# Perceiver layer: key blocks of ten, seven times twelve, and four tiles, with the projections ordered anew

**Trace summary.** One profiled execution on the slowest core, in us unless ns is written; L12 is line 12 of the kernel. 1 busy time (PEld: TensorE's weight loads), 2 busy tenths in 40 slices (PEclk: granted clock), 3 DMA queues, 4 the chain that ended last, 5 costly groups with the idle time before them and its releaser, 6 DMA issues.

```text
span 968.3 us, 33889 instructions
## 1 busy us (share of the span) xinstructions
PE 928.8 (96%) x14373; PEld 665.2 (69%) x14375; DVE 757.6 (78%) x2022; ACT 581.6 (60%) x1556; POOL 214.0 (22%) x157
## 2 busy tenths in 40 slices
PE   4999999999999999999999999999999999688998
PEld 3777776777777777777777777777776665344886
DVE  6577677778777877787778777877789999856995
ACT  4365556665666566656665666666666665534874
POOL 3112212221122112311231123112211110101797
PEclk9999999999999999999999999999999999599999
DMA  9211111021112111211121112111111101593691
GB/s 222 95 46 46 30 52 46 19 62 45 46 43 38 46 45 46 35 46 46 45 35 45 46 48 33 46 46 54 27 46 46 19 8 28 195 329 128 202 356 40
DMA packets 85671, 69.57 MB, mean 72 GB/s; under 512 B 55424, under 2 KB 75792, under 8 KB 82064
## 3 DMA queue, kind: packets, MB, share of 16 engines
q1 hardware_dynamic: 85136, 67.41, 23.6%
q10 hardware_dynamic: 384, 0.00, 0.0%
HBM read 67.14 MB, written 0.26 MB: 70 GB/s over the span
## 4 chain that ended last, share of the span: by engine, by line
PE 76%; DVE 12%; POOL 5%; issue 3%; ACT 1%; DMA 1%; SPq 1%; POOLq 0%; DVEq 0%; ACTq 0%
PE bank_k L460 15%; PE bank_v L455 15%; PE bank_k L455 11%; PE bank_v L460 9%; PE bank_o L513 9%; PE bank_s L487 8%; POOL expert_lo L946 4%; DVE probT L1000 4%; DVE prob L989 3%; PE bank_s L700 2%; PE bank_t L487 1%; DMA wq_nat<-in_wq 1%; PE bank_t L479 1%; ACT prob L773 1%; PE bank_s L479 1%
## 5 line engine op out<-in xcount | busy, mean ns | idle before, releaser
L773 ACT ACTIVATE prob<-prob,neg_max 128x384 f32<-128x384 f32 (+2 forms) x576 | 330.1, 576 | 260.0 <-DVE neg_max L1016 260.0
L989 DVE CUSTOM_DVE_ANT_0 prob<-bank_s,mask_sb,neg_max 128x384 f32<-128x384 f32 (+2 forms) x288 | 155.9, 579 | 148.8 <-PE bank_t L487 113.9
L905 POOL TENSOR_TENSOR c_lo<-raw,c_hi 128x512 fp32r<-128x512 f32 (+1 forms) x96 | 123.1, 1287 | 539.7 <-ACT c_hi L739 539.7
L1000 DVE STREAM_TRANSPOSE probT<-prob 128x1536 f32<-128x1536 f32 (+2 forms) x144 | 234.5, 1628 | 4.1 <-ACT prob L773 1.9
L989 DVE CUSTOM_DVE_ANT_0 prob<-bank_t,mask_sb,neg_max 128x384 f32<-128x384 f32 (+2 forms) x288 | 155.1, 576 | 0.0
L513 PEld LDWEIGHTS bank_o<-probT,v_ring 128*32 128x32 f32 x6272 | 94.9, 112 | 47.8 <-issue 35.6
L487 PE MATMUL bank_s<-k_ring,q_sb 32*32 32x384 f32 (+1 forms) x2048 | 112.7, 483 | 6.0 <-DVE nm_raw L989 5.9
L487 PE MATMUL bank_t<-k_ring,q_sb 32*32 32x384 f32 (+1 forms) x2048 | 116.0, 485 | 0.0
L513 PE MATMUL bank_o<-probT,v_ring 128*32 128x64 f32 x6272 | 106.6, 224 | 6.6 <-DVE probT L1000 6.6
L773 ACT ACTIVATION_READ_ACCUMULATOR prob<-prob,neg_max 128x1 f32 x576 | 109.0, 189 | 0.0
L455 PE MATMUL bank_v<-c_hi,wk_hi 128*128 128x512 f32 (+1 forms) x228 | 92.7, 407 | 0.4 <-DVE wk_lo L1082 0.4
(11 more groups left out here) (234 smaller groups left out, 1454.9 us busy)
## 6 DMA issues: line engine op xcount, KB each, us to landing
raw<-in_ctx_rest SPq DMA_DIRECT2D x24, 1024.0 KB, 4.9
expert<-in_wg SPq DMA_DIRECT2D x16, 512.0 KB, 5.4
expert<-in_wu SPq DMA_DIRECT2D x16, 512.0 KB, 6.4
expert<-in_wd SPq DMA_DIRECT2D x16, 512.0 KB, 7.3
mask_sb<-in_mask SPq DMA_DIRECT2D x112, 48.0 KB, 2.2
wk_nat<-in_wkT SPq DMA_DIRECT2D x4, 256.0 KB, 5.9
wv_nat<-in_wvT SPq DMA_DIRECT2D x1, 1024.0 KB, 8.4
wq_nat<-in_wq SPq DMA_DIRECT2D x4, 256.0 KB, 9.6
```

The costliest lines, as they stand in the source:

```text
L773: nc.scalar.activation(held, held, ACT.Exp, bias=neg_max[s % 2][:, n:n + 1], scale=-1.0, accum_out=row_sum[s % 2][:, n:n + 1]).then_inc(pr ...
L905: nc.gpsimd.tensor_tensor(c_lo[c % 2][:, cc, 0:w], raw[c % 2][:, cc, 0:w], c_hi[c % 2][:, cc, 0:w].bitcast(F32), ALU.subtract)\
L989: nc.vector.tensor_tensor_reduce(out=prob[u % PROB_SLOTS][:, r, 0:w], in0=ps_head[r][:, 0:w], in1=mask_sb[:, t, 0:w], scale=-1.0, scalar=n ...
L1000: nc.vector.transpose(probT[p % 2][:, :, 0:tiles_of(s), Q * (u % 2):Q * (u % 2 + 1)], prob[u % PROB_SLOTS][:, :, 0:cols_of(s)] .rearrange( ...
```

**Timings so far.**

- time, median of 3 runs: 970.44 us (969.68 to 970.66)
- the profiled execution's own time: 970.76 us
- its span: 968.3 us
- PE busy: 928.8 us (96%), 14373 matmuls
- DVE busy: 757.6 us (78%)
- ACT busy: 581.6 us (60%)
- POOL busy: 214.0 us (22%)

**Computes.**

```python
def _L0_xattn_ref(x, cond, mask, wq, bq, wk, bk, wv, bv, wo, bo):
    q = _w8a8_linear(x, wq, bq).reshape(B, N, H, D).transpose(0, 2, 1, 3)     # N = 128
    k = (cond @ wk.T + bk).reshape(B, L, H, D).transpose(0, 2, 1, 3)          # L = 12544
    v = (cond @ wv.T + bv).reshape(B, L, H, D).transpose(0, 2, 1, 3)
    scores = jnp.einsum('bhnd,bhld->bhnl', q, k) * inv_sqrt_d + mask[:, None]
    attn = jax.nn.softmax(scores, axis=-1)
    o = jnp.einsum('bhnl,bhld->bhnd', attn, v)
    return _w8a8_linear(o.transpose(0, 2, 1, 3).reshape(B, N, C), wo, bo)

x = x + _L0_xattn_ref(_layernorm(x), ctx_2048, mask, ...)
x = x + _L0_attn_ref(_layernorm(x), ...)      # gated linear attention
x = x + _L0_ffn_ref(_layernorm(x), ...)       # 16 experts, top 2
```

**Patch.** The blocks hold ten, seven times twelve, and four tiles. Every block but the last takes three chunks; the last has chunk 24 alone. The keys of the first block lie so in the ring that one matmul reads all ten tiles. In the last long block all value groups come before the key parts 1 to 3 of its second and third chunks. Fifteen groups instead of nine come before the first pair of units, and 180 instead of 173 before the last long block. The high halves of chunk 24 are made in two pairs of the last long block, two parts in each. The load of chunk 2 stands ahead of that of `wo`.

```diff
--- before.py
+++ after.py
@@ -54,15 +54,16 @@
 EXPERT_SLOTS = 7
 
 
-RING = {(0, 0): (0, 1), (0, 1): (2, 1), (0, 2): (4, 1), (0, 3): (6, 1),
-        (1, 0): (8, 1), (1, 1): (0, 2), (1, 2): (1, 5), (1, 3): (3, 2),
-        (2, 0): (4, 2), (2, 1): (9, 1), (2, 2): (2, 3), (2, 3): (0, 3),
-        (3, 0): (9, 1), (3, 1): (1, 1), (3, 2): (4, 1), (3, 3): (7, 1),
-        (4, 0): (0, 4), (4, 1): (1, 4), (4, 2): (2, 4), (4, 3): (3, 4),
-        (5, 0): (1, 1), (5, 1): (5, 1), (5, 2): (9, 1), (5, 3): (0, 4),
-        (6, 0): (7, 2), (6, 1): (2, 1), (6, 2): (6, 2), (6, 3): (1, 4),
-        (7, 0): (3, 1), (7, 1): (2, 4), (7, 2): (7, 1), (7, 3): (0, 1),
-        (8, 0): (3, 1), (8, 1): (5, 1), (8, 2): (0, 1), (8, 3): (2, 1)}
+
+RING = {(0, 0): (0, 1), (0, 1): (3, 1), (0, 2): (6, 1), (0, 3): (9, 1),
+        (1, 0): (0, 1), (1, 1): (3, 3), (1, 2): (4, 3), (1, 3): (5, 3),
+        (2, 0): (0, 1), (2, 1): (3, 1), (2, 2): (6, 1), (2, 3): (9, 1),
+        (3, 0): (0, 1), (3, 1): (3, 3), (3, 2): (4, 3), (3, 3): (5, 3),
+        (4, 0): (0, 1), (4, 1): (3, 1), (4, 2): (6, 1), (4, 3): (9, 1),
+        (5, 0): (0, 1), (5, 1): (3, 3), (5, 2): (4, 3), (5, 3): (5, 3),
+        (6, 0): (0, 1), (6, 1): (3, 1), (6, 2): (6, 1), (6, 3): (9, 1),
+        (7, 0): (0, 1), (7, 1): (3, 3), (7, 2): (4, 3), (7, 3): (5, 3),
+        (8, 0): (0, 1), (8, 1): (0, 1), (8, 2): (1, 1), (8, 3): (0, 1)}
 
 
 def width_of(c):
@@ -76,11 +77,11 @@
 
 
 def chunks_of(s):
-    return (0, 1) if s == 0 else (23, 24) if s == BLOCKS - 1 else (3 * s - 1, 3 * s, 3 * s + 1)
+    return (24,) if s == BLOCKS - 1 else (3 * s, 3 * s + 1, 3 * s + 2)
 
 
 def block_of(c):
-    return 0 if c < 2 else min((c + 1) // 3, BLOCKS - 1)
+    return c // 3
 
 
 def cols_of(s):
@@ -97,14 +98,15 @@
 
 
 
-GROUPS = [(0, k) for k in range(6)] + [(1, k) for k in (0, 1, 4, 5, 6, 7, 2, 3)]
-for _s in range(1, BLOCKS - 1):
+GROUPS = [(0, k) for k in range(6)] + [(1, k) for k in (0, 4, 5, 6, 7, 1, 2, 3)] + [(2, k) for k in (0, 1, 4, 5, 6, 7, 2, 3)]
+for _s in range(1, BLOCKS - 2):
     _a, _b, _c = chunks_of(_s)
     GROUPS += [(_a, k) for k in range(8)] + [(_b, k) for k in (0, 1, 4, 5, 6)] + [(_c, 0), (_b, 7)]\
         + [(_c, 1), (_b, 2), (_b, 3)] + [(_c, k) for k in (4, 5, 6, 7, 2, 3)]
-_a, _b = chunks_of(BLOCKS - 1)
-GROUPS += [(_a, k) for k in (0, 1, 4, 5, 6, 7)] + [(_b, k) for k in (0, 1, 4, 5, 6, 7)]\
-    + [(_a, 2), (_b, 2), (_a, 3), (_b, 3)]
+_a, _b, _c = chunks_of(BLOCKS - 2)
+GROUPS += [(_a, k) for k in range(8)] + [(_b, k) for k in (0, 4, 5, 6, 7)] + [(_c, k) for k in (0, 4, 5, 6, 7)]\
+    + [(_b, 1), (_c, 1), (_b, 2), (_b, 3), (_c, 2), (_c, 3)]
+GROUPS += [(NB - 1, k) for k in (0, 4, 5, 6, 7, 1, 2, 3)]
 PLACE = {g: n for n, g in enumerate(GROUPS)}
 ALL_GROUPS = len(GROUPS)
 
@@ -115,10 +117,14 @@
 
 
 SPLITS = {}
-for _c in range(2, NB):
+for _c in range(2, NB - 1):
     for _k in range(CC):
-        _late = block_of(_c) < BLOCKS - 1 and _c == chunks_of(block_of(_c))[-1]
+        _late = _c == chunks_of(block_of(_c))[-1]
         SPLITS.setdefault(first_group(_c) - (4, 3, 2, 2)[_k] if _late else first_group(_c) - 5 + _k, []).append((_c, _k))
+
+
+
+LAST_SPLITS = {ALL_PAIRS - PAIRS - 4: (0, 1), ALL_PAIRS - PAIRS - 3: (2, 3)}
 
 
 def groups_through(c):
@@ -138,12 +144,12 @@
 
     s, q = p // PAIRS, p % PAIRS
     if s == 0:
-        return 9 + (5 * q + 1) // 2
+        return 15 + (11 * q + 2) // 4
     if s < BLOCKS - 2:
-        return 29 + 24 * (s - 1) + 3 * q
+        return 37 + 24 * (s - 1) + 3 * q
     if s == BLOCKS - 2:
-        return 173 + (0, 3, 6, 8, 10, 12, 14, 16)[q]
-    return 190 + (0, 2, 4, 5, 6, 7, 8, 8)[q]
+        return 180 + (0, 3, 6, 8, 9, 10, 10, 12)[q]
+    return 194 + (0, 1, 2, 3, 3, 4, 4, 4)[q]
 
 
 def piece_of(c, g):
@@ -402,6 +408,7 @@
             for i in range(NI):
                 sp.dma_start(sel[Q * i:Q * (i + 1), :, :], eye[0:Q, 0:Q].unsqueeze(1).to_broadcast([Q, NI, Q]))\
                   .then_inc(sel_landed, 16)
+            load_ctx(2)
             sp.dma_start(wo_nat[:, :, :], wo).then_inc(wo_landed, 16)
             for s in range(1, BLOCKS):
                 for c in chunks_of(s):
@@ -472,16 +479,15 @@
                     rows = slice(D * r, D * (r + 1))
                     for i in range(NI):
                         to = ps_head[r][Q * i:Q * (i + 1), :]
+                        first, step = RING[(s, g)]
+                        n = len(chunks)
                         if s == 0:
-                            for c, off in ((0, 0), (1, width_of(0))):
-                                n = width_of(c) // Q
-                                keys = k_ring[rows, piece_of(c, g), 0:P * n].rearrange("p (j k) -> p j k", j=n)
-                                mm = nc.tensor.matmul(to[:, off:off + Q * n].rearrange("p (j a) -> p j a", j=n),
-                                                      q_sb[rows, g, Q * t:Q * (t + 1)], keys[:, :, Q * i:Q * (i + 1)],
-                                                      start=True, stop=True, tile_position=(D * r, Q * i))
+                            keys = k_ring[rows, first:first + n, :].rearrange("p n k -> p (n k)")[:, KB - KB0:n * KB]\
+                                .rearrange("p (j k) -> p j k", k=P)
+                            mm = nc.tensor.matmul(to[:, 0:cols_of(0)].rearrange("p (j a) -> p j a", a=Q),
+                                                  q_sb[rows, g, Q * t:Q * (t + 1)], keys[:, :, Q * i:Q * (i + 1)],
+                                                  start=True, stop=True, tile_position=(D * r, Q * i))
                         else:
-                            first, step = RING[(s, g)]
-                            n = len(chunks)
                             keys = k_ring[rows, first:first + step * (n - 1) + 1:step, :]\
                                 .rearrange("p n (j k) -> p n j k", k=P)
                             mm = nc.tensor.matmul(to[:, 0:P * n].rearrange("p (n j a) -> p n j a", n=n, a=Q),
@@ -552,8 +558,9 @@
                     mm = nc.tensor.matmul(bank["t0"][:, g * T:(g + 1) * T], wqT[:, c, g * P:(g + 1) * P],
                                           xqT[:, c, :], start=(c == 0), stop=(c == CC - 1))
             mm.then_inc(q_made, 1)
-            project(8, 0)
-            project(8, 1)
+            for n in range(8, groups_at(0)):
+                project(n, 0)
+                project(n, 1)
             pe.wait_ge(q_ready, 1)
 
             for p in range(ALL_PAIRS):
@@ -746,7 +753,7 @@
                     w = NI * width_of(c)
                     if piece_free_after(c, k) > 0:
                         act.wait_ge(scored, HEADS * piece_free_after(c, k))
-                    nc.scalar.activation(k_ring[:, piece_of(c, k), 0:w], ps_group[n % 2][:, 0:w], ACT.Identity,
+                    nc.scalar.activation(k_ring[:, piece_of(c, k), KB - w:KB], ps_group[n % 2][:, 0:w], ACT.Identity,
                                          bias=bk_c[:, k:k + 1]).then_inc(kept, 1)
                 else:
                     tile = tiles_before(c) + k - G
@@ -827,6 +834,8 @@
                 exponentials(2 * p, (2, 3))
                 for n in todo[2:]:
                     evict_and_split(n)
+                for cc in LAST_SPLITS.get(p, ()):
+                    split(NB - 1, cc)
                 if p == WO_STEP + 4:
                     act.wait_ge(wo_turned, 1)
                     nc.scalar.activation(woT[:, 0:2, :].rearrange("p c o -> p (c o)"), bank["a"][:, :].bitcast(BF16),
```

**After the run.** New time over old: 1.0156, so slower.

The changed kernel took 985.77 us (median of four runs, 984.97 to 987.53), the kernel before 970.06 us (median of four): 1.0156 times as long, with a 95% interval of 1.014 to 1.0172. That is 15 to 16 us slower, where 968.8 us had been forecast. The profiled span grew by 16.6 us, from 968.3 to 984.9.

The account below looks back on a forecast made before the run. TensorE sets the time up to the last long block, VectorE from inside it on; +18.8, -18 and -1.5 were summed to about -1 to -2 us, giving 968.8 us, 8 times in 10 between 964.5 and 974.

Parts of the forecast that it names:

- should stay: Last long block: its 79.7 us in the kernel before were expected to remain unchanged.
- the last block, forecast at -18: Last block: 61 to 63 us before, expected to take about 45 with four tiles, so -18 us.
- the way up to the last long block: Head through the start of the last long block: TensorE's added work and small waits start it near +18.8 us.
- what follows: After the last block's scores: the last exponentials and last apply shrink, -1.5 us; behind the attention nothing moves.
- a four-tile pair: Last block: a pair of units takes 5.6 us, against 7.53 at eight tiles; the slope alone gave about 5.3.
- groups at the head cost their full length: Ahead of the last long block: seven more projection groups on TensorE, 2.72 us each, +19.0 us.
- The terms for the groups, the scores and the apply: Up to the last long block: seven groups +19.0 us, first-block scores -7.2, applying ten tiles instead of six +4.0.
- The waits: Head and first block: late split of chunk 2 may cost 1 us, preparing wo on VectorE about 2.
- VectorE's preparation of wo: First block: preparing wo now falls among ten-tile pairs and costs about 2 us.

**Why the forecast of about no change was wrong, and the kernel became 15 us slower.**

**The main cause, in numbers.** The change takes four key tiles from the last block, whose pace VectorE sets, and puts them into the first, where TensorE sets it. By the traces the first scores start 20.3 us later and the last long block 22.6 us later (718.23 against 695.63 us). To pay for that, the last block became 13.9 us shorter (49.22 against 63.14). So the trade loses 8.7 us, the largest part. Another 7.1 us go in the last long block (89.96 against 82.86), 5.7 of them because the spread split of chunk 24 holds TensorE and VectorE. With 0.8 us behind the attention that is the whole of 16.6 us of span.

**The steps that failed, by size**, of a forecast that had -0.7 us as the sum of its terms (it named -1 to -2, and 968.8 us): the last long block, which "should stay", grew by 7.1; the last block, forecast at -18, gave -13.9; the way up to the last long block, forecast at +18.8, was +22.6; and what follows, forecast at -1.5, was +0.8. The forecast contradicts itself in the second: it prices a four-tile pair at 5.6 us instead of 7.53, and eight such pairs save 15.4 us, not 18. With its own price it would have come to 1.9 us slower than before.

**That groups at the head cost their full length** was forecast and is shown. With six groups' matmuls added in front of the first pair of the kernel before, it took 986.15 instead of 970.98 us: 15.2 us for 6 x 2.72 = 16.3 us of matmuls. With the first pair only delayed by three groups, 8 us, and no work added, it took 971.86 us, 1.0005 times as long (0.9991 to 1.002). So VectorE's idle time at the head, 20.3 us in one piece in the changed kernel, is at most a small part of the cause; the added TensorE work is the main one.

**That the last long block "should stay" was the step that failed worst**, with 7.1 us. The forecast carried the block's 79.7 us over from the kernel before, and never asked when the input of its groups is ready. The change moves the high halves of chunk 24 to two pairs, two parts in each, and the second two are made behind the exponentials of the later pair: high halves at 782.40, low ones from 783.09 to 785.59, while TensorE wants the group some 5.5 us earlier. TensorE works in order, so the scores behind the group wait too, and VectorE stands for 5.82 us. Then the group itself runs at a granted clock of 0.50 and takes 5.07 us, where a group behind scores took about 2.95. With all four splits put in the earlier pair and nothing else changed, the kernel took 978.55 us, 1.0066 times the kernel before where the changed one took 1.0156: 7 to 9 us come back, and the last long block falls to 84.3 us. VectorE's waits for scores fall with it from 12.0 to 6.2 us, where they were 6.0 before the change. The 1.4 us by which this block is still longer than before were not placed. With the wait taken away altogether (chunk 24 projected from other data) it took 979.28 us, no less. So the late input comes from the spreading over two pairs, and the load of the chunk isn't late.

How the two clock levels show in the rows: the matmuls of 512 columns start 0.43 us apart at a granted clock of 0.50 (786.30, 786.72, 787.15 us), and 0.23 us apart at 1.00 (793.42, 793.65, 793.88 us).

The Trainium skill, page "TensorE: Matmul & The Clock Gate", section "Wait — 56ns, not 53.3ns?", has 426.7 ns cold and 215.7 ns warm for such matmuls back to back. The trace agrees with the first number; for the second this kernel, which loads other weights for every matmul, has 230, and that is what counts here.

**The forecast of the tail's gain was 18 us for the last block, and it was 13.9.** The pace of a four-tile pair came out as estimated from the twelve- and eight-tile pairs: 5.39 us, against 5.3 to 5.6. (The estimate had 9.9 us for twelve tiles, an eighth of the whole block; inside it a pair takes 9.67, and the slope from there to 7.53 gives 5.39.) So the miss lies beside the pairs. Eight such pairs are 43.1 us; the block took 49.2. Before, eight pairs of 7.53 are 60.2 of 63.1 us. The rest at the edge of the block grew from 2.9 to 6.1 us. At most 1.3 us of these 3.2 are the clock's: in the changed kernel it was 0.69 from 816 to 820 us, an apply of twelve tiles took 2.63 us, and VectorE waited 1.1 us for it. With the split put right the clock was 1.00 there, the same apply took 1.55, this wait was gone, and the block took 47.9 us. With the late split still there but seven groups of the first block cut down, the apply took 1.55 as well and the block 48.3, so the slow apply doesn't come with every late split. Another part can be read from the order of the code: the last transposes of the last long block are done in the last block, before the change too, and at 1.8 us each they are 1.1 us longer than a four-tile one, but only 0.5 us longer than an eight-tile one. Over the whole last block TensorE was busy for 74% of the time instead of 87%, at a mean granted clock of 0.73 instead of 0.89. The 1.5 us that were to be saved behind the last scores didn't come: what follows took 0.8 us longer, and why is open.

**The head and the first block were forecast at 18.8 us, and the last long block started 22.6 us later.** The terms for the groups, the scores and the apply were right: a ten-tile unit scores in 0.75 us (0.76 forecast) and applies in 1.27, and together they make 15.4 us (15.8 forecast). The waits were forecast at 3 us and were 4.3: 1.3 us for the split of chunk 2 and 0.9 for the first keys, where 1 us was allowed; 0.7 for VectorE's preparation of wo, not 2; and 1.4 us for ScalarE's eviction of a key part just ahead of the last long block, where the kernel before has no wait. Another 1.5 us, which the forecast didn't have, came from the very start (the first key group of chunk 1 ended at 32.39 instead of 30.86 us): the last group of chunk 0 took 4.61 us instead of about 2.8, at a mean granted clock of 0.84 from 19 to 30 us. That leaves 1.4 us unplaced. The clock was 0.84 there in all four traced kernels with the new blocks, and 1.00 in all four with the old ones. Before that group TensorE had waited 1.93 to 2.12 us in the new ones, and at most 1.54 in the old ones, for ScalarE, which stands behind the load of chunk 1. The first masks are now 40 KB a transfer instead of 24 and stand behind chunk 1 in the queue; that they slow it was not tested.

**One run of keys for the first block is a gain, and a smaller one than its matmuls.** Done alone in the kernel before it gave 964.41 against 971.41 us, 7.0 us, though 16 units each became 0.67 us shorter (10.7 us). TensorE had waited for nothing in that block; now it waits 2.5 us for VectorE and 0.9 us for GpSimd. The same shows in the changed kernel: with seven groups among the scores of its first block cut to one matmul each, 17.5 us of matmuls, it became only 5 us faster (981.14 us), and waits for ScalarE's evictions and VectorE's masks appeared. So this run was no measure of what the moved groups cost, six of which lie in front of the scores; adding them at the head was. Of its 17.5 us the block became 5.5 shorter, 5.5 came back as waits, and 1.5 as slower matmuls behind the longest of them (granted clock 0.70 from 92 to 97 us); about 5 us stay open.

**What the shape costs with the split put right.** With the split put right the change still takes 978.6 us, and that holds the gain of the one run of keys. The kernel before with that gain alone takes 964.4. So ten, twelve and four tiles are about 14 us worse than six, twelve and eight. The traces of these two kernels (spans 978.5 and 961.5 us) show the trade with both put right, the split and the keys of the first block: the last long block starts 30.0 us later (719.04 against 689.02), and the last block is 15.2 us shorter (47.88 against 63.12). Priced by rows, TensorE gets seven groups of 2.72 us ahead of the last long block, 19.0 us, and for the four tiles 3.4 us of scores (16 x (0.75 - 0.54)) and 3.7 us of applies (8 x (1.27 - 0.81)): 26.1 us. VectorE is freed of 8 x (7.53 - 5.39) = 17.1 us. Moving the tiles from VectorE's stage to TensorE's can't pay at these prices, since in the tail TensorE did those groups while VectorE was the slower anyway.

**What to carry to other kernels.**

Price work that is moved between stages at the rate of the engine that sets each: what it costs where it goes, less what it frees where it came from; here 26.1 us against 17.1. Then look up, for the last user of every buffer, when its input is ready, not only how much work stands in the stage: one split made a pair too late held two engines for more than 5 us, in a stage where VectorE's work was the same (75.4 us of busy time against 75.3). And when a part of a stage gets cheaper, ask how far behind the next engine stands; here it took back a third.

**What was not expected of the hardware.**

- After a wait of 5.54 us in a stage where TensorE was partly idle, its granted clock was 0.50 for the next group of matmuls: 5.07 instead of about 2.95 us. The slow group cost 2.1 us on top of the wait.
- At the start a wait of 1.93 to 2.12 us went with a granted clock of 0.84 in the 11 us around it (0.66 from 25 to 30 us) in four kernels out of four; in the four where the wait was 1.54 us or less, the clock stayed at 1.00. That the wait is what lowers it was not tested.
- VectorE's masked minimum and 32x32 transposes fall by equal steps with their columns, but not in proportion: masks of 384, 256 and 128 columns stand in the chain at 0.53, 0.40 and 0.26 us, transposes of twelve, eight and four tiles at 1.70, 1.17 and 0.64 us. So a third of the columns costs a half and three eighths of the time. By the same steps some 3.3 us of a pair's 5.39 don't depend on the tiles (5.39 less the 2.14 that four tiles save).
